# The last layer norm of the attention stage is issued behind the start of the low-rank weight chain

### Which function is being tuned?

```python
# per core: x is [2048, 1024]
q = x @ w_q.T + b_q;  k = x @ w_k.T + b_k;  v = x @ w_v.T + b_v      # q, k: 129 wide
scores = q @ concat(k_0, k).T          # one sink key k_0 with value v_0
out = softmax(scores) @ concat(v_0, v)
x1 = layernorm(x + (x + out))
Wl = up_aux @ (lora_up @ (lora_down @ down_aux))                      # ranks 50, 4, 100
y = layernorm(x1 + x1 @ W.T + b + x1 @ Wl.T)
```

### What does the change do?

The body of VectorE's attention loop is split into a head (the reciprocal of the row sum) and the layer norm. For the last tile the head is issued at its old place and the layer norm behind the copies of A and B. The semaphore counts are renumbered to match. ScalarE scales the last tile ahead of the first transpose copy and takes the square root of the last norm after the copy of transpose 3. Apart from this, the copy of the second half of packTf to PTsink moves from the GpSimd queue to SyncE's, behind the first half, and TensorE waits for both on one semaphore.

```diff
-VC_Y = lambda j: V0C + 3 * j + 2
-VC_R1 = lambda j: V0C + 3 * j + 3
+VC_Y = lambda j: (V0C + 3 * j + 2) if j < NT - 1 else V0C + 49
+VC_R1 = lambda j: (V0C + 3 * j + 3) if j < NT - 1 else V0C + 50
-V_A, V_B = V0D + 1, V0D + 2
+V_A, V_B = V0C + 47, V0C + 48
-_SORDER += [("tp", 0), ("o1", NT - 1), ("tp", 1), ("sq", NT - 1)]
-_SORDER += [("tp", _j) for _j in range(2, 14)]
+_SORDER += [("o1", NT - 1), ("tp", 0), ("tp", 1), ("tp", 2), ("tp", 3),
+            ("sq", NT - 1)]
+_SORDER += [("tp", _j) for _j in range(4, 14)]
-DLP_PACKT = 16
-DGP_PACKT = 16
-DGP_ALL = 80
+DLP_PACKT = 32
+DGP_ALL = 64
 # gpsimd
-                g.wait_ge(v, V_PACKT)
-                g.dma_start(PTsink[0:1, :], packTf[16:32, :]).then_inc(dgp, 16)
 # sync
                 sy.dma_start(Qe2[1:2, :], packTf[0:16, :]).then_inc(dlp, 16)
+                sy.dma_start(PTsink[0:1, :], packTf[16:32, :]).then_inc(dlp, 16)
 # tensor, ahead of the second pass and of the attention stage
                 te.wait_ge(dlp, DLP_PACKT)
-                te.wait_ge(dgp, DGP_PACKT)
 # vector
-                for j in range(NT):
+                def p6a_head(j):
                     p = j % 2
                     ve.wait_ge(t, TC(j))
                     ve.reciprocal(rls[p], PL[p][:, 0:1])
                     ve.drain().then_inc(v, 1)
+
+                def p6a_ln(j):
+                    p = j % 2
                     ve.wait_ge(sc, SCC_O1(j))
                     ve.wait_ge(dx[j % 2], DX_X(j))
                     ve.scalar_tensor_tensor(ys[p][:, 0:512], xs[p][:, 0:512], 2.0,
...
                     ve.tensor_scalar(X1f[:, j * D:(j + 1) * D], ys[p][:, :],
                                      r1p[p], nmrp[p], OP.mult, OP.add)
                     ve.drain().then_inc(v, 1)
-                ve.wait_ge(t, TC(NT - 1))
+
+                for j in range(NT - 1):
+                    p6a_head(j)
+                    p6a_ln(j)
+                p6a_head(NT - 1)
                 ve.memset(Bb, 0.0)
                 ve.wait_ge(t, T_A)
                 ve.tensor_copy(Ab, FO[0][0:4, :])
...
                 ve.wait_ge(t, T_B)
                 ve.tensor_copy(Bb[0:50, :], FO[0][0:50, :])
                 ve.drain().then_inc(v, 1)
+                p6a_ln(NT - 1)
                 for c in range(ND):
```

More of the change, by code:

```diff
@@ L81 @@
 T_CT = lambda c: _T_CT[c]
-V_A, V_B = V0D + 1, V0D + 2
-V_WEFF = lambda c: V0D + 2 + c + 1
 _V_Z = [0] * NT
```

### What does the profiler show before the change?

How to read it: one execution, slowest core, us unless ns; L and a number is a source line. 1 busy time by engine, 2 the same in 40 slices (tenths; PEclk the granted TensorE clock), 3 DMA queues, 4 the chain that set the end, 5 groups by cost and what they waited for, 6 DMA issues and landing times.

```text
span 459.6 us, 5172 instructions; the slowest of 8 cores (453.5 to 459.6 us)
## 1 busy us (share of the span) xinstructions
PE 378.9 (82%) x1893; PEld 167.1 (36%) x1893; DVE 195.1 (42%) x322; ACT 106.1 (23%) x126; POOL 18.2 (4%) x38
## 2 busy tenths in 40 slices
PE   0645999999888489879999999999938878999993
PEld 0212333334333123334444444444415454333331
DVE  7000133333599700004545535445453324667764
ACT  0203100000000159833112121121132242342333
POOL 8400000000000000010000000000000000000000
PEclk9998999999899889999999999999975559999998
DMA  7999100000000030061121211211212411223223
GB/s 130 161 162 171 24 0 0 1 0 1 0 1 1 0 92 1 1 107 56 47 91 48 77 61 47 92 47 53 85 46 91 139 46 45 92 93 139 114 115 138
DMA packets 10728, 30.06 MB, mean 65 GB/s; under 512 B 1744, under 2 KB 2896, under 8 KB 10704
## 3 DMA queue, kind: packets, MB, share of 16 engines
q1 hardware_dynamic: 6368, 21.57, 13.4%
q0 software_dynamic: 4336, 8.16, 11.4%
HBM read 28.95 MB, written 8.39 MB: 81 GB/s over the span
## 4 chain that ended last, share of the span: by engine, by line
issue 38%; PEld 29%; PEldq 10%; DVE 9%; DMA 7%; ACT 3%; POOL 2%; DVEq 2%; ACTq 0%; POOLq 0%
DMA AR<-xT 6%; PEld pv L413 6%; PEld pq L414 5%; PEld pv L328 5%; PEld pq L471 4%; DVE mcols L543 4%; PEld pv L454 4%; DVE modd L546 2%; PEldq L391 2%; PEldq L441 2%; PEldq L480 1%; PEld pq L415 1%; DVE modd L547 1%; POOL AR L230 1%; POOL AR L232 1%
## 5 line engine op out<-in xcount | busy, mean ns | idle before, releaser
L415 PE MATMUL pq<-Vh,AR 128*128 128x512 bf16 x256 | 97.2, 380 | 0.0
L414 PE MATMUL pq<-Vh,AR 128*128 128x512 bf16 x256 | 96.4, 377 | 0.0
L471 PE MATMUL pq<-Vh,AR 128*128 128x512 bf16 x256 | 60.4, 379 | 5.6 <-issue 5.2
L328 PE MATMUL pv<-AR 128*128 128x512 bf16 x256 | 57.8, 379 | 3.9 <-issue 3.9
L536 DVE TENSOR_TENSOR Vh<-pv,X1f 128x1024 bf16<-128x1024 f32 x16 | 19.6, 1226 | 83.6 <-PEq L332 83.6
L413 PE MATMUL pv<-Vh,AR 128*128 128x1 bf16 x256 | 42.1, 164 | 7.1 <-DVEq L568 4.8
L413 PEld LDWEIGHTS pv<-Vh,AR 128*128 128x128 bf16 x256 | 25.0, 98 | 43.3 <-issue 14.5
L471 PEld LDWEIGHTS pq<-Vh,AR 128*128 128x128 bf16 x256 | 23.8, 97 | 39.0 <-issue 12.8
L328 PEld LDWEIGHTS pv<-AR 128*128 128x128 bf16 x256 | 23.9, 97 | 37.9 <-issue 11.4
L414 PEld LDWEIGHTS pq<-Vh,AR 128*128 128x128 bf16 x256 | 24.5, 96 | 29.0
L567 DVE RECIPROCAL smalls<-pv 128x1 f32<-128x1 f32 x16 | 2.7, 168 | 73.7 <-PEq L416 73.7
(11 more groups left out here) (121 smaller groups left out, 427.3 us busy)
## 6 DMA issues: line engine op xcount, KB each, us to landing
xs<-x SPq DMA_DIRECT2D x16, 512.0 KB, 3.2
out<-o1s SPq DMA_DIRECT2D x15, 512.0 KB, 2.6
AR<-xT POOLq DMA_DIRECT2D x8, 512.0 KB, 19.6
xs<-WT SPq DMA_DIRECT2D x8, 512.0 KB, 3.2
AR<-wvT POOLq DMA_DIRECT2D x8, 256.0 KB, 31.5
AR<-wqkT POOLq DMA_DIRECT2D x8, 64.5 KB, 16.0
X1f<-bvb SPq DMA_DIRECT2D x1, 512.0 KB, 3.2
QmT<-lpack POOLq DMA_DIRECT2D x1, 512.0 KB, 5.3
```

The source lines that it names most:

```text
L328: ins = te.matmul(pv[tt % 2][:, n0:n1], XT[:, c * S + tt * 128: c * S + (tt + 1) * 128], wvb[:, c * D + n0: c * D + n1], start=(c == 0), s ...
L414: te.matmul(PO[j % 2][:, 0:512], lhs, r1_, start=first, stop=last)
L415: te.matmul(PO[j % 2][:, 512:1024], lhs, r2_, start=first, stop=last)
L471: te.matmul(FO[j % 2][:, n0:n1], X1T[:, c * S + j * 128: c * S + (j + 1) * 128], WeffT[:, c * D + n0: c * D + n1], start=(c == 0), stop=False)
```

### How long did it take before?

| what | value |
|---|---|
| time, median of 2 runs | 461.06 us (459.18 to 462.94) |
| the profiled execution's own time | 461.47 us |
| span of its slowest core (core 7) | 459.6 us |
| spans of the 8 cores | 453.5 (core 6) to 459.6 us |
| granted TensorE clock, core 6 / core 7, mean | 0.957 / 0.940 |
| PE busy | 378.9 us, 82% |
| DVE busy | 195.1 us, 42% |
| ACT busy | 106.1 us, 23% |
| PE busy in the first four slices (11.5 us each), tenths | 0, 6, 4, 5 |

### What did the forecast say?

TensorE was taken to wait for VectorE between attention and FFN, then creep at half clock. Core 6 saves some 8.5 us of 453.5, ending near 445; the slowest core gains about 15: 446 us, range 442 to 457.

### What happened to the run time?

Change in run time: -1.4%.

The changed kernel takes 454.93 us (median of 11 runs, 453.5 to 457.56) against 461.86 us for the kernel before (10 runs). The ratio is 0.986, with a 95% interval of 0.983 to 0.989: faster by 1.4%, about 7 us, where about 15 us were forecast. The time lies inside the stated range of 442 to 457 us, in the case "within 2%" that had a chance of 0.22. The profiled execution took 455.64 us, its slowest core 453.8 us.

The account below looks back on a forecast made before the run.

Parts of the forecast that it names:

- the case "within 2%": Whole kernel: the time stays within 2% of the kernel before; chance 0.22, against 0.75 faster and 0.03 slower.
- The step that failed: Seam between attention and FFN: at full clock the FFN starts near 362.3 instead of 378.99, 16.7 us less on that core.
- the new gap: Seam, ahead of ct 2: TensorE waits about 1.9 us for the last norm and first WeffT add; the clock must hold.
- the first stage: Earlier part of the kernel: gaps of 1.6 to 2.7 us mostly kept the clock, taken as support for its holding.
- pairs of ct and transpose at the full clock: Seam, ct/tp pairs: every 2.22 us instead of 3.51, as seen late on core 6.
- a rival with the clock at half: Seam: inserted norm leaves the clock at half, late WT loads stretch the pairs and eat the gap; 461 us, no separate chance.
- The second case of the prediction: Seam: if the clock falls on even one core, only the removed gap is gained; near 456 us, no separate chance.
- the removed gap: Seam, TensorE's 5.94 us idle time before B: removing it alone gains about 5 us.
- Moving the packTf copy: After the score-maximum pass: no effect expected, as both copies still land in time on one queue.
- The early start of B: Seam: the A copy can start at 336.1 instead of 341.95, and B at 337.6.

### Why the mechanism was right and the size wrong

**The main cause.** The kernel became 1.4% faster because TensorE no longer idles 5.9 us between attention and FFN, an idle time that had also taken its clock to half for most of what follows. Both parts count. The clock's: in the kernel before, left in its order but with extra matmuls in that wait, B (the second product of the low-rank chain) starts as late as ever and the time is 454.1 us, against 454.9 for the change and 461.9 before. The wait's own: in two profiles of the new order, one with the packTf copy put back and one with early loads, five cores kept the half clock to the end all the same, and on them the stretch from the first transpose to the first FFN matmul took 39.5 to 39.7 us, against 46.3 to 46.6 before. The prediction named this mechanism. In the profile of the change itself it held on every core: the stretch went from about 46.4 us on seven cores and 38.3 on the eighth to 32.6 to 35.1.

How the 7 us divide in an average execution is not shown. The traced cores whose clock stayed at half to the end of the stretch, and only these, had a mean clock of 0.945 to 0.949, and the slowest core has such a value in 4 of the 11 executions of the changed kernel. There the gain would be that of the removed wait alone.

**The step that failed** is the sum for the stretch at the full clock: "At the full clock ct 2 to ct 7 take until 357.7, the last transposes until 362" (ct are the eight blocks of the low-rank weight), 29.8 us on every core, hence 15 us gained. The slowest core of the profile had 35.1 us instead. The sum rests on two things that the changed kernel does not give, and a third lies outside it.

First, that the clock holds through the new gap on all eight cores. The gap was forecast at 1.9 us and measured at 2.12, but in it, or behind waits of 1.5 and 2.0 us further on, the clock fell on seven of eight cores in the profile, for 3 to 10 us. In another profile of the same seam, with only the packTf copy put back, it stayed at half to the end on four cores. The prediction took its comfort from the first stage, where waits of 1.6 to 2.7 us "mostly" kept the clock. "Mostly" for one core is not enough for a time that is the slowest of eight. The wait ahead of B itself had a warning: on seven cores of the kernel before, the clock went to half 1.7 to 2.2 us into that wait, so a gap of 1.9 us was not safe. The clock (the number behind the busy times) of two parts of this wait on core 0, where TensorE is idle from 335.6 to 341.6 us:

```profile
335.60:337.20 1.60, 0.00 (x0) 0.00 (x0) 1.45 (x3) 0.00 (x0) 0.00 (x0) 1.00 0.00 0
337.40:341.50 4.10, 0.00 (x0) 0.00 (x0) 3.17 (x5) 1.06 (x2) 0.00 (x0) 0.50 0.45 128
```

Second, that pairs of ct and transpose at the full clock come every 2.22 us. That was taken from three pairs on the one core that had recovered early, while its loads of WT, issued during the slow pairs, were still ahead. In the changed kernel the pairs came every 2.75 us on the one core whose clock held throughout. With two buffers each load waits for the add two blocks back and needs 3.6 us in the median on that core, so the adds waited 9.8 us for loads there. The change makes this worse than it was: the second load needs the buffer that the last layer norm reads, so that it is issued 10.3 us after the first transpose instead of 6.4, while the ct blocks start 7 us earlier. With the old order and the wait filled, at the full clock, the pairs came every 2.2 to 2.4 us. The trace of before already showed late loads: of the last four adds on the core that recovered early, which started 2.3 to 2.9 us apart, three waited for their load. The prediction named such loads only as a rival with the clock at half.

Third, the forecast kept the rest of the kernel as one profile had it. It put the slowest core's span at 445.0 us, and the profile of the change has 453.8 on the same core. Of these 8.8 us, 5.3 lie in the stretch above and 3.5 in the first stage, whose code did not change: this core started the value projections at 54.1 us, before at 50.6. Over all cores and profiles of this case that start lies between 49.4 and 54.6 us, in the old order (49.4 to 54.6) as in the new (49.5 to 54.1). Nothing ties it to the change, and its cause stays open.

**The second case of the prediction,** 456 us "if it falls on even one core", is within 1.1 us of the result, in part by luck. It gave the removed gap alone as about 5 us, where 6.6 were measured (46.3 to 39.7). And in the profile of the change no core stayed at half to the end; the time came out near 456 us there because of the late loads, short falls and the first stage.

**That the clock and the loads account for the missing time in the stretch** is shown by doing both: with the loads early and the new gap filled it takes 30.1 to 30.3 us on all cores, against 29.8 forecast, and the kernel 449.0 us. Each alone gained nothing or next to it (454.6 and 454.1 us). With early loads alone, one core still lost its clock in the 2.1 us gap and needed 39.7 us. With the gap alone filled, waits of 1.5 to 2 us for late loads let the clock fall further on. The two faults hide each other behind the slowest core.

The Trainium skill, page "TensorE: Matmul & The Clock Gate", section "HAM oscillation — how this bites in real kernels", describes a related pattern: short bursts of matmuls between waits for transfers of about 3 to 5 us, where the clock comes down again in every such wait. The traces agree in part. With the new gap filled, the clock fell on five cores, each time behind a wait for a late load, but these waits were 1.45 to 1.98 us long, shorter than the page's, and other waits for loads in the same profile, up to 1.56 us, brought no fall.

**What was right.** Moving the packTf copy does nothing that can be measured: put back, the time is 454.3 us, and TensorE runs through to the first matmul that needs the copies without a wait in either kernel. The early start of B (5.1 us after the first transpose, 10.8 before) and the place of the new gap were as forecast.

**What is left.** With both faults gone the time is 449.0 us, 3 us above the forecast of 446. In that profile the slowest core's span is 446.5 us where 445.0 were forecast: 0.5 us of that lie in the stretch and 1.0 outside it. The value projections start between 49.6 and 52.0 us, depending on the core, and the attention stage takes 134.3 us instead of 132.7 on three of eight cores. The change touches neither and no run here separates them.

### What carries over to other kernels?

Price a wait of TensorE by the rows behind it as well: if the granted clock is at half there, the wait costs its own length and the slow stretch. Adding throwaway matmuls to the wait tests this in one run. Read the full-speed rate of a loop only where every supply, the loads too, is in steady state, and ask whether moving an instruction delays the release of a buffer that a load needs. Where the slowest core sets the time, a mishap that a core meets with a chance of about one half is the expected case, and two such faults may both have to go before either shows a gain. The parts that the change leaves alone vary from core to core as well: a forecast for the slowest core needs a range for them too.

### What did the runs show of the hardware?

- The wait of 2.1 us ahead of ct 2 took the clock to half on 13 of the 20 cores that met it (the change, the change without the packTf part, the change with early loads), and no clock fell there on the 16 cores where 8 matmuls filled it. The other four of the 24 cores had a short fall before it, and with it a shorter wait.
- How long it then stays down differs as much: about 3 us on four of those 13 cores, 10 us on four, and past the end of the seam, some 27 us, on five. One of the last kind was busy for 11.36 of 14.0 us at clock 0.50. Nothing seen in the profiles tells which of these a core will get.
- On those other four cores the clock fell for 3.4 us with no wait longer than 0.4 us ahead of it in the seam.
- The mean span of the cores fell from 456.0 to 448.7 us and that of the slowest from 459.7 to 453.2 us, about 7 us each. So the slowest core was 3.7 us above the mean before and 4.5 us with the change; with the waits kept out of the seam it was 2.7 us above (444.5 and 447.2 us), and with the old order and its wait filled 2.6 us (449.2 and 451.8 us).
